# Gate products in pieces and one row's key scores moved into the lead-in of a Mamba, cross attention and FFN decoder layer

### Which function is being tuned?

```python
x = layernorm(x + mamba(x))             # x: 16 x 64 x 512
x = layernorm(x + cross_attention(x, ctx))
x = layernorm(x + ffn(x))               # ternary weights, 512 -> 1792 -> 512

def mamba(h):                           # 1024 channels, 16 states each
    x, gate = split(h @ W_in.T)
    x = silu(causal_conv4(x) + conv_b)
    ts, Bm, Cm = rms of the three parts of (x @ W_x.T)       # 32, 16, 16 wide
    dt = softplus(ts @ W_dt.T + b_dt)
    for t in range(64):
        state = state * exp(dt_t * A) + (dt_t * x_t) * B_t    # 1024 x 16
        y_t = (state * C_t).sum(states)
    return ((y + x * D) * silu(gate)) @ W_out.T

def cross_attention(q, ctx):            # the 64 tokens are the channels, the 512 columns the positions
    k, v = Wk @ ctx, Wv @ ctx
    context = softmax(k, over positions) @ v.T                # 8 heads of 64
    out = Wo @ (context.T @ (softmax(Wq @ q, over the head's channels) * 64 ** -0.5)) + bo
    return out / norm(out) * g * 8
```

### What does the change do?

- The gate products (2 halves x 4 matmuls of 512 columns) become 16 pieces of 256 columns, all issued before the first drive, among the steps of the lead-in. Their exponentials and bounds also come earlier.
- The key scores of the first row go into four banks that are free then, and are made, with the copies they read and the maxima over them, in the lead-in. All other key work moves 4 steps ahead in the loop.
- `dt` groups 1 and 2 are projected behind the first drives, into the banks of `y` and of the output. The first three drives wait for the four key maxima.
- One of the three later sets of diagonals moves from VectorE to GpSimd. The decay ring has 4 places in place of 3.
- The loads of `wk` and of the first context come ahead of the gate weights; the load of `wout` waits for the first half of C.
- 14 matmuls whose results nobody reads stand ahead of the queries.

```diff
@@ -30,11 +30,12 @@
 FC = FF // P
 FGROUPS = [(0, 512), (512, 512), (1024, 512), (1536, 256)]
 TILES = KC * BC
-DRING, SRING, PRING, QRING = 3, 4, 3, 4
+DRING, SRING, PRING, QRING = 4, 4, 3, 4
 DRIVES = 3
 SUM_LAG, GATED_LAG, BACK_LAG, COPY_LAG, OUT_LAG = 2, 3, 6, 7, 8
 DT_GROUPS = [(0, 2), (2, 4), (4, 8)]
-WARM = 5
+WARM, QUERY_WARM = 5, 14
+PIECES = 2 * 2 * KC
 LN_EPS, RMS_EPS = 1e-5, 1e-6
 NORM_SCALE = 2.0 ** 20
 EXP_MOST = 2.0 ** 120
@@ -44,10 +45,10 @@
 
 
 KEY_USES = [f"key{c}" for c in range(KC)] + [f"pos{c}" for c in range(KC)] + ["ctx", "mat0", "mat1"]
-ATT = ["ucat"] + [f"{n}.{j}" for j in range(BC) for n in KEY_USES]
-
-
-READY_STEP, KEY_STEP = {0: 3, 1: 9}, {0: 5, 1: 18}
+ATT = ["ucat"] + [f"{n}.{j}" for j in range(BC) for n in KEY_USES if j > 0 or "key" not in n]
+
+
+READY_STEP, KEY_STEP = {1: 7}, {0: 1, 1: 14}
 KEY_PLAN = {
     "act": [("ready", 0, 0), ("pos", 0, 6), ("pos", 1, 6), ("pos", 2, 8), ("pos", 3, 8), ("ctx", 0, 11)],
     "dve": [("ready", 0, 2), ("key", 0, 3), ("key", 1, 3), ("key", 2, 5), ("key", 3, 5), ("mat", 0, 13), ("mat", 1, 13)],
@@ -60,7 +61,8 @@
 
 def key_work(engine, step):
     return [(name, j, c) for j in range(BC) for name, c, after in KEY_PLAN[engine]
-            if (READY_STEP if name == "ready" else KEY_STEP)[j] + after == step]
+            if (j > 0 or name not in ("ready", "key"))
+            and (READY_STEP if name == "ready" else KEY_STEP)[j] + after == step]
 
 
 def dt_group(d):
@@ -106,7 +108,8 @@
         bank = [whole.enter_context(nc.psum_tensor(f"bank{i}", [P, 512], F32)) for i in range(8)]
         drive_ps, y_ps, out_ps, att_ps, prep_ps = [bank[0], bank[1], bank[3]], bank[2], bank[4], bank[5:7], bank[7]
         ssm_ps = bank[4]
-        dt_ps = [prep_ps, att_ps[0], att_ps[1]]
+        dt_ps = [prep_ps, y_ps, ssm_ps]
+        lead_ps = [bank[0], bank[1], bank[2], bank[3]]
 
         ident, ones = sb("ident", [P, P]), sb("ones", [P, P])
         blocks, two_eyes, means = sb("blocks", [P, P]), sb("two_eyes", [P, L]), sb("means", [P, 64])
@@ -208,8 +211,9 @@
             sem("decay_done"), sem("drive_full"), sem("scan_done"), sem("prod_done"), sem("sum_done"))
         yg_done, yb_full, y_done, out_done = sem("yg_done"), sem("yb_full"), sem("y_done"), sem("out_done")
         att_full, att_free = sem("att_full"), [sem("att_free0"), sem("att_free1")]
-        cs_hi, cs_lo, km_done, nkm_done, kdiag_done, rz_done = (
-            sem("cs_hi"), sem("cs_lo"), sem("km_done"), sem("nkm_done"), sem("kdiag_done"), sem("rz_done"))
+        cs_hi, cs_lo, km_done, nkm_done, kdiag_done, rz_done, lead_full = (
+            sem("cs_hi"), sem("cs_lo"), sem("km_done"), sem("nkm_done"), sem("kdiag_done"), sem("rz_done"),
+            sem("lead_full"))
         ln_step, ln_log, ln_root = sem("ln_step"), sem("ln_log"), sem("ln_root")
         x1_done, q_full, qm_done, q_sub, q_exp, qz_done, qr_done, q_norm = (
             sem("x1_done"), sem("q_full"), sem("qm_done"), sem("q_sub"), sem("q_exp"), sem("qz_done"), sem("qr_done"),
@@ -248,10 +252,10 @@
                 load(f"win{p}", win[:, p, :, :], w_x_half[p])
             load("wx", wx[:, :, :], w_x)
             load("wdt", wdt[0:RK + 1, :], w_dt)
+            load("wk", wk_raw[:, :], wk)
+            load("ctx0", c2[0][:, :], ctx[0])
             for h in range(2):
                 load(f"wing{h}", wing[:, h, :, :], w_gate_half[h])
-            load("wk", wk_raw[:, :], wk)
-            load("ctx0", c2[0][:, :], ctx[0])
             load("ctx_t0", ctx1[0][:, :, 0:64], ctx_t[0])
             load("wv", wv_sb[:, :, :], wv)
             load("wo", wo_sb[:, :, :], wo)
@@ -261,6 +265,7 @@
             sp.wait_ge(c_stored, 16 * BC)
             for g in range(NG):
                 load(f"c{g}", c_all[:, g * GS:(g + 1) * GS, :, :], c_mem[g * GS:(g + 1) * GS].partition_broadcast(P))
+            need(sp, "c0")
             load("wout", wout[:, :, :], w_out)
             load("ctx1", c2[1][:, :], ctx[1])
             load("ctx_t1", ctx1[1][:, :, 0:64], ctx_t[1])
@@ -369,8 +374,8 @@
                     kdiag[:, :, :], ident[:, :].unsqueeze(1).to_broadcast([P, KC, P]),
                     nkm[:, :].unsqueeze(2).to_broadcast([P, KC, P]), ALU.mult).then_inc(kdiag_done, 1)
 
-            for b in range(BC):
-                diagonals(b, 0)
+            for b, g in ((0, 0), (1, 0), (1, 1)):
+                diagonals(b, g)
             for s in range(UNITS + 1):
                 for name, j, c in key_work("pool", s):
                     if name == "pos" and c == 0:
@@ -430,6 +435,16 @@
             for p in range(1, PAIRS):
                 tap0(p)
                 silu(p - 1)
+
+            def first_row_high():
+                act.wait_ge(const_done, 1)
+                act.activation(ones_r[:, :], ones[:, :], ACT.Copy).then_inc(ones_r_done, 1)
+                need(act, "wk")
+                act.activation(wk_hi[:, :], wk_raw[:, :], ACT.Copy).then_inc(wk_hi_done, 1)
+                need(act, "ctx0")
+                act.activation(cs[0][:, :], c2[0][:, :], ACT.Copy).then_inc(cs_hi, 1)
+
+            first_row_high()
             silu(PAIRS - 1)
             act.preload_act_table_set(LOG_EXP)
 
@@ -499,10 +514,6 @@
 
             def keys(name, j, c):
                 if name == "ready":
-                    if j == 0:
-                        act.activation(ones_r[:, :], ones[:, :], ACT.Copy).then_inc(ones_r_done, 1)
-                        need(act, "wk")
-                        act.activation(wk_hi[:, :], wk_raw[:, :], ACT.Copy).then_inc(wk_hi_done, 1)
                     need(act, f"ctx{j}")
                     act.activation(cs[j][:, :], c2[j][:, :], ACT.Copy).then_inc(cs_hi, 1)
                 if name == "pos":
@@ -516,6 +527,7 @@
                         act.wait_ge(att_full, ATT.index("mat1.0") + 1)
                     act.activation(gt[0:65, :], held[0:65, :], ACT.Copy).then_inc(free, 1)
 
+            gate_exps(0)
             softplus(0)
             act.wait_ge(neg_done, 1)
             decays(0, 0)
@@ -529,15 +541,14 @@
                 if s // 2 + 2 < UNITS // BC:
                     decays(s // 2 + 2, s % 2)
                 if s == 0:
+                    gate_exps(1)
+                if s == 1:
+                    gate_sigmoids(0)
+                if s == 2:
                     softplus(2)
                 if s == 3:
-                    gate_exps(0)
-                if s == 4:
-                    gate_sigmoids(0)
+                    gate_sigmoids(1)
                 if s == 5:
-                    gate_exps(1)
-                if s == 6:
-                    gate_sigmoids(1)
                     act.wait_ge(const_done, 2)
                     copy_ucat()
                 for d in chunk_at(s, HIGH_STEP):
@@ -634,6 +645,18 @@
             dve.tensor_scalar(g8[:, :], gain_sb, float(np.sqrt(DH) * np.sqrt(NORM_SCALE)), None,
                               ALU.mult).then_inc(g8_done, 1)
 
+            def key_maximum(held, c):
+                return dve.tensor_reduce(km[:, c:c + 1], held[:, :], AX_X, ALU.max)
+
+            def first_row_maximum(c):
+                dve.wait_ge(lead_full, c + 1)
+                key_maximum(lead_ps[c], c).then_inc(km_done, 1)
+
+            dve.wait_ge(wk_hi_done, 1)
+            dve.tensor_tensor(wk_lo[:, :], wk_raw[:, :], wk_hi[:, :].bitcast(F32), ALU.subtract).then_inc(wk_lo_done, 1)
+            dve.wait_ge(cs_hi, 1)
+            dve.tensor_tensor(cs[0][64:P, :], c2[0][64:P, :], cs[0][64:P, :].bitcast(F32),
+                              ALU.subtract).then_inc(cs_lo, 1)
             dve.wait_ge(rms_root, 1)
             dve.tensor_tensor(tst[0:RK, :], ssm_ps[0:RK, 0:P], rms[0:RK, :], ALU.mult).then_inc(tst_done, 1)
 
@@ -642,6 +665,7 @@
 
             dve.tensor_tensor(bcn[RK:64, :, :, :], both(ssm_ps[RK:64, 0:P]), both(rms[RK:64, :]),
                               ALU.mult).then_inc(bcn_done, 1)
+            first_row_maximum(0)
             dve.wait_ge(b_full, 1)
             held_b = ssm_ps[:, 2 * P:2 * P + BC * NS].rearrange("p (b n) -> p b n", b=BC)
             dve.tensor_copy(b_hi[:, :, :].bitcast(F32R), held_b).then_inc(b_hi_done, 1)
@@ -712,23 +736,18 @@
 
             def keys(name, j, c):
                 if name == "ready":
-                    if j == 0:
-                        dve.wait_ge(wk_hi_done, 1)
-                        dve.tensor_tensor(wk_lo[:, :], wk_raw[:, :], wk_hi[:, :].bitcast(F32),
-                                          ALU.subtract).then_inc(wk_lo_done, 1)
                     dve.wait_ge(cs_hi, j + 1)
                     dve.tensor_tensor(cs[j][64:P, :], c2[j][64:P, :], cs[j][64:P, :].bitcast(F32),
                                       ALU.subtract).then_inc(cs_lo, 1)
                 if name == "key":
                     held, free = att_filled(dve, f"key{c}.{j}")
-                    if j > 0 and c == 0:
+                    if c == 0:
                         dve.wait_ge(nkm_done, j)
```

(80 more changed lines are left out.)

### Where does the old version spend its time?

How to read it: one execution, slowest core, us unless ns; L and a number is a source line. 1 busy time by engine, 2 the same in 40 slices (tenths; PEclk the granted TensorE clock), 3 DMA queues, 4 the chain that set the end, 5 groups by cost and what they waited for, 6 DMA issues and landing times.

```text
span 193.7 us, 2749 instructions; the slowest of 8 cores (189.9 to 193.7 us)
## 1 busy us (share of the span) xinstructions
PE 148.0 (76%) x674; PEld 103.0 (53%) x674; DVE 105.5 (54%) x196; ACT 91.1 (47%) x248; POOL 71.0 (37%) x91
## 2 busy tenths in 40 slices
PE   0398348659948489996959799659899879899960
PEld 0397136334536377665737457222467864788840
DVE  0037244790497596677796635139844635345542
ACT  2035538950972757875767501113425664234511
POOL 7102217385426139883819573120522600000000
PEclk9999755557996979999999999965556999999995
DMA  6999529944980000000000000899997000000001
GB/s 173 250 296 340 179 47 332 282 135 107 400 252 0 0 3 0 2 2 0 3 0 0 0 0 3 308 324 284 269 355 221 6 0 0 0 3 2 0 0 54
DMA packets 5067, 22.44 MB, mean 116 GB/s; under 512 B 1563, under 2 KB 1819, under 8 KB 3900
## 3 DMA queue, kind: packets, MB, share of 16 engines
q1 hardware_dynamic: 4044, 11.15, 18.8%
q0 software_dynamic: 864, 11.01, 18.0%
q10 hardware_dynamic: 144, 0.10, 0.2%
HBM read 21.99 MB, written 0.27 MB: 115 GB/s over the span
## 4 chain that ended last, share of the span: by engine, by line
PE 61%; DVE 15%; issue 9%; ACT 7%; DMA 3%; POOL 2%; DVEq 1%; ACTq 0%; SPq 0%; POOLq 0%
PE bank L1172 7%; PE bank L974 5%; DVE state L700 5%; PE bank L900 5%; PE bank L1129 4%; PE bank L1107 4%; PE bank L958 4%; PE bank L1037 4%; PE bank L989 3%; DMA win<-in_w_x_half 3%; PE bank L960 3%; PE bank L1115 3%; PE bank L917 3%; PE bank L1193 2%; ACT decay L470 2%
## 5 line engine op out<-in xcount | busy, mean ns | idle before, releaser
L360 POOL TENSOR_TENSOR prod<-state,c_all 128x512 f32<-128x512 f32 x32 | 41.7, 1323 | 26.2 <-DVE state L700 26.2
L470 ACT ACTIVATE decay<-dt,neg_a 128x126 f32<-128x126 f32 x128 | 40.0, 390 | 5.0 <-DVE state L700 3.6
L700 DVE TENSOR_TENSOR_SCAN state<-decay,bank 128x512 f32<-128x512 f32 x32 | 37.9, 1210 | 2.7 <-PE bank L960 2.2
L958 PE MATMUL bank<-diag_hi,du_t 128*128 128x512 f32 x32 | 18.3, 573 | 14.4 <-DVE state L700 10.5
L958 PEld LDWEIGHTS bank<-diag_hi,du_t 128*128 128x128 f32 x32 | 6.8, 214 | 21.1 <-issue 20.7
L974 PE MATMUL bank<-ident,prod 128*128 128x128 f32 x128 | 17.1, 278 | 0.2 <-POOL prod L360 0.2
L974 PEld LDWEIGHTS bank<-ident,prod 128*128 128x128 f32 x128 | 14.8, 142 | 3.2 <-issue 2.4
L900 PE MATMUL bank<-xt,win 128*128 128x128 f32 x64 | 9.5, 318 | 7.9 <-DMA win<-in_w_x_half 7.9
L1107 PE MATMUL bank<-wq_sb,x 64*128 64x512 f32 x16 | 13.1, 1103 | 2.9 <-DVE x L779 2.8
L398 POOL TENSOR_TENSOR eq<-xq,qr 128x512 f32<-128x512 f32 x8 | 8.3, 1041 | 18.9 <-DVE qr L811 15.5
L960 PE MATMUL bank<-diag_lo,du_t 128*128 128x512 f32 x32 | 14.3, 448 | 0.0
(11 more groups left out here) (161 smaller groups left out, 274.6 us busy)
## 6 DMA issues: line engine op xcount, KB each, us to landing
gw<-in_gate_w POOLq DMA_DIRECT2D x2, 1792.0 KB, 10.3
uw<-in_up_w POOLq DMA_DIRECT2D x2, 1792.0 KB, 11.6
dw<-in_down_w POOLq DMA_DIRECT2D x2, 1792.0 KB, 21.8
win<-in_w_x_half SPq DMA_DIRECT2D x4, 512.0 KB, 8.3
wing<-in_w_gate_half SPq DMA_DIRECT2D x2, 1024.0 KB, 13.9
wout<-in_w_out SPq DMA_DIRECT2D x1, 2048.0 KB, 13.2
c_all<-c_mem SPq DMA_DIRECT2D x2, 512.0 KB, 5.6
gs_bc<-in_gate_s SPq DMA_DIRECT2D x1, 896.0 KB, 16.4
```

The lines of the kernel that those rows point to most:

```text
L360: pool.tensor_tensor(prod[:, u // BC % PRING, :, b, :], state[:, u % SRING, :, :], c_all[:, g * GS:(g + 1) * GS, b, :], ALU.mult).then_inc ...
L470: ins = act.activation(decay[:, q % DRING, :, n, 1:L], dt[:, d, :].rearrange("p (b l) -> p b l", b=BC)[:, :, 1:L], ACT.Exp, scale=neg_a[:, ...
L700: dve.tensor_tensor_scan(state[:, u % SRING, :, :].rearrange("p n l -> p (n l)"), decay[:, q % DRING, b, :, :].rearrange("p n l -> p (n l) ...
L958: pe.matmul(to, du_t[:, d % 4, b, :], diag_hi[:, b, states, :].rearrange("p n l -> p (n l)"), start=True, stop=False)
```

### How long did it take before?

| | us |
|---|---|
| median of 3 runs | 194.2 (194.06 to 194.21) |
| the profiled execution's own time | 195.29 |
| its span on the slowest core | 193.7 |
| spans of the 8 cores | 189.9 to 193.7 |
| busy: TensorE (PE), its weight loads (PEld) | 148.0, 103.0 |
| busy: VectorE (DVE), ScalarE (ACT), GpSimd (POOL) | 105.5, 91.1, 71.0 |

### What did the forecast say?

Bounds: the lead-in chain to the first scan, TensorE's program order early in the loop, half-speed TensorE during the queries. 194.2 - 8 - 1 - 0.5 - 2 = 182.7, raised to 184.0 us for GpSimd and ScalarE; range 179.0 to 190.0.

### Did it help?

The edit saved 3.9% of the run time.

The changed kernel takes 187.56 us (median of 4 runs, 185.52 to 188.3) against 194.2 us. The ratio is 0.9611, with a 95% interval of 0.9506 to 0.9716: 3.9% faster.

A forecast was written before the change was run, and what follows sets the result against it.

The forecast's parts named there:

- the largest term: First to eighth scan: without gate products and key scores, about 16 us instead of 24, a gain of about 8 us.
- The wait that the gate products made: First part of the loop: gate products stand between drives in TensorE's program order; the first half alone takes 5.09 us.
- The first part of the loop: First to eighth scan: about 2.3 us a unit instead of 3.5, a gain of about 8 us.
- The lead-in: Before the first scan: four maxima cost 2.7 us, no wait for dt groups 1 and 2; scan at 34.5 us, gain 1.
- The later loop: Key work in the loop: it only moves four steps ahead; no gain was given to it.
- the wider decay ring: Decay ring in the loop: the wider ring saves perhaps 0.5 us.
- The queries: Query stretch: fillers gain 4 to 5 us if the clock stays at 2.4 GHz, else cost up to 4; mean gain 2.

### Why was the prediction right in its sum, and where its terms were not?

The forecast was 184 us, with a range of 179 to 190; measured were 187.56 us, a gain of 6.6 us by the two medians and 7.6 by the ratio of 0.9611, where 10 were forecast. The direction was right, and so was the place of the largest term; its size and the wait that it named were not, and four other terms missed.

**The main cause.** The gate work left the first part of the loop. Put as pieces among the lead-in's steps, with its exponentials and bounds earlier, alone, in the kernel before, it brought the ratio 0.9756, about 4.7 us of 194.2. Put back alone into the changed kernel, it moved the median core's span from 182.1 to 184.2 us up to 187.1 to 187.9, over four executions each. The small copies that the key scores read are a second part of about the same size (below); which of the two is larger, the runs don't decide.

**The wait that the gate products made: right place, wrong link.** I had said that the products stand between two drives on TensorE and so hold the scans. The products did take 5.09 us there, most of it at 1.2 GHz, and the fourth and fifth scans start 6.6 us apart (42.54 and 49.13 us). But the fifth scan's drive was ahead of them. The slowest core of the kernel before, VectorE, then TensorE, then ScalarE (start us, us, engine, operation, idle time and what ended it):

```profile
42.54 1.21 DVE L700 TENSOR_TENSOR_SCAN state<-decay,bank 128x512 f32<-128x512 f32 x1
48.79 0.43 DVE L686 TENSOR_SCALAR sg<-sg 128x512 f32<-128x512 f32 x1 [5.04 <-ACT sg L479]
49.13 1.21 DVE L700 TENSOR_TENSOR_SCAN state<-decay,bank 128x512 f32<-128x512 f32 x1
52.43 0.69 DVE L691 TENSOR_TENSOR sg<-bank,sg 128x512 f32<-128x512 f32 x1 [2.09 <-ACT sg L487]
...
42.47 0.63 PE L960 MATMUL bank<-diag_lo,du_t 128*128 128x512 f32 x1
47.42 0.80 PE L958 MATMUL bank<-diag_hi,du_t 128*128 128x512 f32 x1
...
37.93 3.60 ACT L470 ACTIVATE decay<-dt,neg_a 128x126 f32<-128x126 f32 x12
48.08 0.60 ACT L479 ACTIVATE sg<-bank 128x512 f32<-128x512 f32 x1 [6.55 <-PE bank L917]
```

The fifth scan's drive ended at 43.10 us and its decays at 41.53. VectorE's own order held it: the bound of the gate's exponentials stands before that scan, and VectorE idled 5.04 us for it, while ScalarE waited 6.55 us for the products. All eight cores show this wait, 5.0 to 5.6 us. The sixth scan stood behind the gate's next step on VectorE in the same way, with 2.09 us idle, though its drive had ended at 48.46 us. TensorE's order delayed the sixth drive, which began at 47.42 us. The Trainium skill ("PSUM — Partial Sum Buffer", section "Engine vs sequencer instructions") says that matmuls start and complete in program order; the trace agrees, with that drive behind the products. No run left the products in place and moved only VectorE's steps of the gate, so how much that alone would give is not shown.

A second effect goes along with the pieces: TensorE was at 1.2 GHz for 24 us, from about 22 to 46 us, on every core of the kernel before, and for 10 to 14 us, from about 35 us on, in the changed kernel. No run separates what the clock gave from what the order gave.

**The first part of the loop: size too large.** I took 8 us off the 24 between the first and the eighth scan. Over the cores' medians the stretch went from 24.4 to 18.3 us, 6.1 us. With the gate work alone put back it was 24.7 us.

**The copies that the key scores read: no term at all.** They were left out of the sum. In the kernel before, the remainders of wk and of the first context stood on VectorE between the sixth and the seventh scan, 1.78 and 0.69 us, and these scans started 4.06 us apart. With only the copies made in the lead-in, and the loads they need moved earlier, they started 1.52 us apart and the whole kernel took 190.91 us (ratio 0.9816, 3.6 us).

**The lead-in: wrong sign.** The first scan was forecast at 34.5 us, 1 us earlier; it came at 36.1 by the median of the cores, 0.7 us later. I had named the two terms, four maxima on VectorE against drives that no longer wait for the later dt, and mis-sized both. With the key scores and maxima put back in the loop the first scan came at 32.1 us: the scores in the lead-in cost 4.0 us there, not the 2.7 of the four reductions (0.68 us each), since the drive waits until the last of them and other small steps stand between. With only the drives put first in the kernel before, it came at 32.8 us, a gain of 2.6, where the forecast needs 3.7.

**The later loop: missed.** "Only moves four steps ahead", I wrote of the key work, and gave it nothing. From the 16th scan to the last the changed kernel takes 34.7 us against 37.1; with the key work at its old steps it took 37.2. For the whole kernel the balance of the key part is open: the variant with it put back took 187.34 us, the changed one 187.56, while their median cores in the profiled executions ended at 185.1 and 183.3 us. The half microsecond given to the wider decay ring was nothing: with three places the kernel took 186.13 us.

**The queries: wrong.** The fillers were forecast at 2 us of gain on average. From the first query to the turn of the second block's result the changed kernel takes 34.4 us where it took 32.9, and without the fillers it took 186.18 us in all, no more than with them. They kept the clock at 2.4 GHz for the first queries, but on the slowest core it fell at 124.6 us, after TensorE had been busy 4.06 of 5.24 us, and stayed at 1.2 GHz until about 138 us. I had read the idle time ahead of the queries as the cause of the low clock. With that time filled the clock fell all the same, 7 us later; what makes it fall there is not shown by a run.

**How much was luck.** From the eighth scan to the last the kernel gained 4.1 us, for which the sum had 0.5. That made up for 1.9 us too much in the first part, for the lead-in (0.7 lost, 1 forecast as gained) and for the queries (1.5 lost, 2 forecast as gained). That the total stayed in the range is in part misses of opposite sign.

**Why the parts don't add.** Gate pieces alone 4.7, early copies alone 3.6 and early drives alone 1.0 us make 9.3, and the whole has 7.6. Two things in the traces bear on it. The early drives are cancelled by the maxima ahead of them. And with the gate products gone and the rest as before, TensorE waits between scans at 50 to 65 us and loses its clock (granted 0.57 at 50 to 55 us on one core); summed over that stretch the median core spent 6.1 us at 1.2 GHz, against 3.4 in the kernel before and none in the changed one. How much of the 1.7 us each accounts for is not shown by a run.

### What carries over to other kernels?

When long matmuls that nobody urgently needs stand in an in-order engine's loop, look for slots ahead of the loop, and give them in pieces that fit the waits there. Read on the waiting engine what its next instruction waits for: here the scan's own inputs were ready, and a small step of the gate ahead of it on VectorE was not. And list everything else on the other engines that moves with them, since here the small copies were worth nearly as much as the matmuls. Work that is moved ahead of the first drive is only free if the first drive doesn't wait for it: four maxima there cost 4.0 us, more than the 2.6 that the new order had won alone. Fillers in front of a stage can be worth nothing: here 14 of them moved the fall of the clock by 7 us, and the time did not get shorter.

### What did the runs show of the hardware that was not expected?

The clock stays low long after TensorE is busy again. In the slowest core of the changed kernel it was busy 6.00 of 6.00 us from 131 to 137 us and still at 0.50; in that of the kernel before it was at 0.50 from 128 to 148 us, busy 19.05 of the 20.8 us from 127.5 to 148.3.

How long differs from core to core with the same program, and the time goes with it. In the kernel before's one execution six cores were at half speed for 13.4 to 13.7 us of the stretch from the first query to x2, the turn of the second block's result, and took 32.6 to 32.7 us; two were for 20.2 us and took 35.8. In the changed kernel's the core of 184.0 us was at half speed from about 125 to 138 us, and one of 181.0 us from about 123 to 133 us; their stretches took 34.8 and 32.9 us. The metric takes the slowest of the eight cores: a kernel whose cores end at a median of 183.3 us in its profiled execution has runs from 185.5 to 188.3.
